# Everything after the local layers as two pairs of batches in one written-out order per engine, and the experts' silu from tanh

## The chip, the core and the metric

The kernel runs on one core of one Trainium2 chip. Its engines work side by side, each through its own queue of instructions in program order, and wait for each other by semaphores: TensorE (PE: matrix products; its weight loads are shown as PEld), VectorE (DVE), ScalarE (ACT), GpSimd (POOL), and SyncE (SP), which issues the DMA transfers. The metric is the device time of one execution in microseconds (us).

## What is computed

`x` holds 4 sequences of 256 tokens of 128 numbers, `ctx` as many. Four stages follow one another; each adds a gated attention and a gated FFN of the layernorm of x:

```python
x = x + tanh(g_xattn[0]) * L0_xattn(ln(x), ctx)      # 16 heads
x = x + tanh(g_ffn[0])   * L0_ffn(ln(x))             # 6 layers of local attention (window 32) and FFN
x = x + tanh(g_xattn[1]) * L1_xattn(ln(x), ctx)      # two-way attention, mixed by a sigmoid gate
x = x + tanh(g_ffn[1])   * L1_ffn(ln(x))             # mixture FFN: entmax1.5 gate, gelu
x = x + tanh(g_xattn[2]) * L2_xattn(ln(x), ctx, ctx) # one head, residual, layernorm
x = x + tanh(g_ffn[2])   * L2_ffn(ln(x))             # 8 experts, top two, and a shared expert
x = x + tanh(g_xattn[3]) * L3_xattn(ln(x), ctx)      # 16 heads of 8, softmax over the queries
x = x + tanh(g_ffn[3])   * L3_ffn(ln(x))             # 8 linear experts, softmax over the top two
```

The FFN of stage 2, on which much of the change falls:

```python
scores = softmax(xf @ gate_w.T); idx = top_k(scores + gate_b, 2)     # rw: the scores of these two, else 0
h = silu((xf @ w1 + b1) * (xf @ w3 + b3))            # 8 experts of 176 hidden units
y = sum over experts of rw * (h @ w2 + b2)           # and a shared expert of the same form, ungated
```

## The kernel before

Tokens are kept transposed: x of a batch is 128 x 256, a tile of one PSUM bank is 128 x 512. All numbers are 32-bit, and each product is two matmul instructions in the trace. The batches are b = 0 to 3; a pair is batches (0, 1) or (2, 3).

The first 980 us (the 16-head attention and the six local layers) run in slots of a software pipeline: `pe_cross0`, `pe_local` and their like for ACT, DVE and POOL. The last product of a local query is line 669. What ends the local layers is written out by hand in `pe_drain`, `act_drain`, `dve_drain` and `pool_drain`: the last units, the two-way attention of all four batches (`pe_l1_*`), and the logits of the mixture FFN.

The rest stood in `pe_tail`, `act_tail`, `dve_tail` and `pool_tail` as loops over the batches, one stage behind the other:

- The mixture FFN: products with ctx (lines 2214, 2216), gates, 16-row and 64-row products, gelu; its entmax gate on DVE (`dve_entmax`) for all batches at once.
- The stage-2 attention (`pe_attention`, `act_attention`, `dve_attention`), then layernorm.
- The stage-2 experts. The 9 x 176 hidden units are 13 tiles of 128 rows (the last of 48). For each tile i and batch b, TensorE makes the two up products w1, w3 (lines 2311, 2312) into one bank; ACT copies the third half with its bias (line 2502); DVE multiplies the two (`dve_products2`, line 2644); ACT applies silu (line 2496); DVE multiplies by the gate row of each hidden unit's expert (line 2722); TensorE adds the down product (line 2327), LAG2 = 3 tiles and one behind the ups. The gate rows come out of TensorE too: a 32-row product of 512 columns, a selection matrix by the turned gates (line 2339), one for each pair: pair 0's gates lie in rows 0 to 31 of `gate_turned`, pair 1's in rows 32 to 63.
- Layernorm and queries of stage 3 (line 2355), then its attention in 32 units of half a batch's eight heads: scores (line 2369, 32-row products), the largest of each row on DVE (line 2737), exp on ACT (line 2526) with the sum read behind it, the weighted values (line 2385). Three pairs of banks go round for the scores.
- The last FFN: y of stage 3 (line 2390; DVE lines 2750, 2752), layernorm, logits, gates, then for each 128 tokens eight experts in one 128 x 1024 product (line 2207) and eight adds on DVE (line 2794, 64 in all), and the output DMA.

`pe_idle` (line 780) issues short products of constants in waits. `preload_act_table_set` loads the tables of ACT's functions, a load for each change of set. POOL ends with the key masks of stage 3 (lines 2817, 2820). SP loads the weights of stages 2 and 3 (3525.5 KB) once the last local residual is there, and those of the last stage (713 KB) once the fourth stage-2 residual is there (`l2x_done` at 4).

Of the kernel before, what the change touches and what calls it, by code (L numbers as in the profile page):

```python
# [15 lines left out]
P = 128  # L16
# [66 lines left out]
def repeat(ap, n):  # L83
# [29 lines left out]
    "m2_logits", "m2_scored", "m2_least", "m2_exped", "m2_gate", "m2_turned", "m2_gt", "m2_rows",  # L113
    "m2_made", "m2_third", "m2_prod", "m2_silu", "m2_hidden", "m2_w2", "l2f_done",
    "v3_zeroed", "k3_masked", "s3_made", "s3_least", "s3_exped", "s3_v", "s3_o", "s3_kept",
# [5 lines left out]
class Memory:  # L121
    def __init__(self, stack, nc):
# [61 lines left out]
        windows, turned, keys, spare = 1024, 12288, 22272, 26880  # L184
        free, kept = windows + 2560 - 1024, 7168
        self.l1_heads = [heads(spare, keys), heads(turned, turned + half), heads(free, free + half), heads(kept, kept + half)]
        self.l1_v = [cols(i, BANK) for i in (keys + half, turned + 2 * half, free + 2 * half, kept + 2 * half)]
        self.found = [cols(i, BANK) for i in (windows, turned + 2 * half + BANK, free + 2 * half + BANK, kept + 2 * half + BANK)]
        self.l1_ln = [cols(i, BANK) for i in (windows + BANK, windows + 1024, free + 2 * half + 2 * BANK, kept + 2 * half + 2 * BANK)]
# [12 lines left out]
        self.s3_least = [small[:, 512 + 4 * i:516 + 4 * i] for i in range(4)]  # L202
        self.s3_total = [small[:, 528 + 8 * i:536 + 8 * i] for i in range(4)]
        self.s3_over = [small[:, 560 + 8 * i:568 + 8 * i] for i in range(4)]
        self.s3_bq = small[:, 592:593]
        self.router = [small[:, 768 + 128 * i:896 + 128 * i] for i in range(10)]
        self.gate_turned = part(0, 4096 + RING2 * N, 2 * N)
# [763 lines left out]
def pe_l1f_logits(e, s, m, b):  # L971
    for t in range(NT):
        made = e.matmul(m.bank[2 * b][:, t * E1:(t + 1) * E1], m.xn[b][:, t * P:(t + 1) * P], m.W(7, "proj"),
                        start=True, stop=True, skip_group_check=True)
    made.then_inc(s["m1_logits"], 1)


def pe_drain(e, s, m):
    e.wait_ge(s["xn_scaled"], 22)
    pe_end_last_gate(e, s, m, m.bank[FB], 21)  # L980
    e.wait_ge(s["q_products"], 96)
    pe_end_centre(e, s, m, m.bank[QB], m.x[0])
    e.wait_ge(s["masked"], 93)
    e.wait_ge(s["k_kept"], 94)
    pe_end_scores(e, s, m, 93)
    pe_end_turn_query(e, s, m, 94)
# [1061 lines left out]
SCALE1 = D ** -0.5  # L2048
SCALE3 = DH3 ** -0.5


class Count:
    def __init__(self):
        self.n = 0
# [995 lines left out]
```

## Time and profile before

| | |
|---|---|
| median of the runs | 1325.53 us (1325.2 to 1325.86) |
| the profiled execution | 1326.77 us, its span 1324.6 us |
| TensorE's mean clock in it | 0.984 of full speed |
| busy over the span | PE 1237.9 us (93%), DVE 972.1 (73%), ACT 929.5 (70%), POOL 744.5 (56%) |
| last local query product to the end | 978.8 to 1324.6 us, 345.8 us |

In the rows below, busy time is that of an engine's instructions; register, branch, semaphore and DMA-issuing instructions are not counted. "L2339" is line 2339 of the kernel; "out<-in" names the buffers (banks is PSUM, arena, slot, xn and small are SBUF); the sizes are partitions by elements. Ends of matmuls are modelled, so the starts of two neighbours tell more than their durations. PEclk is the clock that TensorE was granted, as a share of full speed.

### The profile page before, as it was taken

The page shows a single profiled execution, that of the slowest core. Times are in us where ns is not written, and L with a number is a line of the kernel's source. Part 1 is how long each engine was busy: PE and PEld are TensorE (multiplying, and loading weights), DVE is VectorE, ACT ScalarE, POOL GpSimd, SP SyncE. Part 2 cuts the span into 40 slices and gives each one's busy share as a digit, 9 for nine tenths or more (in the row PEclk, how much of TensorE's full clock was granted, in tenths as well). Part 3 has the DMA queues.
Part 4 walks back from the last instruction along what each step waited for, and adds up shares of the span by engine and source line. Part 5 has one row for each costly group of instructions (what it writes and reads, how often), then busy time and mean ns, then how long its engine had stood idle before and what let it go on. Part 6 is the DMA issues. An engine that isn't in the chain of part 4 may idle for free.

```text
span 1324.6 us, 44972 instructions
## 1 busy us (share of the span) xinstructions
PE 1237.9 (93%) x18002; PEld 888.6 (67%) x18002; DVE 972.1 (73%) x2472; ACT 929.5 (70%) x2301; POOL 744.5 (56%) x753
## 2 busy tenths in 40 slices
PE   6999968999999999999999999999999989999887
PEld 4777735676777677767776777677768867775543
DVE  3666657888888788888887888888885645654766
ACT  5777745677777677777776777777778857644980
POOL 3444438888888788777878777888872041000000
PEclk9999998999999999999999999999999979999998
DMA  5000023222224322332233223422230200000000
GB/s 205 1 2 1 1 104 71 69 63 58 63 60 125 81 62 62 103 99 62 62 100 101 63 63 80 127 57 64 71 84 3 110 1 23 1 0 1 1 1 17
DMA packets 68319, 76.95 MB, mean 58 GB/s; under 512 B 14864, under 2 KB 62992, under 8 KB 67600
## 3 DMA queue, kind: packets, MB, share of 16 engines
q1 hardware_dynamic: 68112, 74.07, 20.9%
q8 instruction: 144, 2.36, 0.8%
q14 instruction: 63, 0.52, 0.1%
HBM read 26.31 MB, written 0.52 MB: 20 GB/s over the span
## 4 chain that ended last, share of the span: by engine, by line
PE 43%; ACT 21%; DVE 20%; issue 11%; POOL 4%; DMA 0%; SPq 0%; DVEq 0%; ACTq 0%; POOLq 0%
ACT slot L2526 4%; PE banks L770 3%; PE banks L384 3%; PE banks L755 2%; DVE arena L1566 2%; DVE small L1574 2%; DVE arena L1565 2%; DVE small L1575 2%; PE banks L413 2%; PE banks L398 2%; DVE arena L1567 2%; DVE arena L1587 2%; PE banks L2327 2%; PE banks L2311 2%; ACT arena L1176 2%
## 5 line engine op out<-in xcount | busy, mean ns | idle before, releaser
L1947 POOL TENSOR_TENSOR arena<-arena,small 128x512 f32<-128x512 f32 x93 | 97.0, 1043 | 140.5 <-DVE small L1589 140.5
L1199 ACT ACTIVATE arena<-banks 128x512 f32<-128x512 f32 x94 | 56.2, 598 | 139.8 <-PE banks L706 139.6
L1565 DVE TENSOR_TENSOR arena<-banks,rotary 128x512 f32<-128x512 f32 x192 | 131.7, 686 | 29.5 <-ACT arena L1169 17.7
L1922 POOL TENSOR_TENSOR arena<-arena 128x512 f32<-128x512 f32 x96 | 122.5, 1276 | 34.7 <-DVE arena L1567 34.7
L1927 POOL TENSOR_TENSOR arena<-arena 128x512 f32<-128x512 f32 x95 | 121.2, 1276 | 0.4 <-DVE arena L1567 0.4
L755 PE MATMUL banks<-arena 64*64 64x32 f32 x5824 | 107.0, 221 | 12.6 <-issue 6.7
L556 POOL TENSOR_TENSOR arena<-arena,small 128x512 f32<-128x512 f32 x64 | 66.5, 1040 | 86.6 <-DVE small L490 86.6
L755 PEld LDWEIGHTS banks<-arena 64*64 64x64 f32 x5824 | 95.6, 135 | 23.4 <-ACT arena L1221 9.5
L669 PE MATMUL banks<-slot,z 128*128 128x512 f32 x192 | 101.2, 609 | 7.1 <-DVE arena L1567 3.6
L1934 POOL TENSOR_TENSOR arena<-arena,small 128x512 f32<-128x512 f32 x95 | 99.4, 1046 | 1.0 <-ACT small L1209 0.8
L1941 POOL TENSOR_TENSOR arena<-arena,small 128x512 f32<-128x512 f32 x95 | 99.0, 1042 | 0.0
L689 PE MATMUL banks<-slot,z 128*128 128x512 f32 x192 | 98.3, 594 | 0.0
L678 PE MATMUL banks<-slot,z 128*128 128x512 f32 x192 | 98.0, 592 | 0.0
L770 PE MATMUL banks<-arena,slot 128*128 128x128 f32 x720 | 97.8, 279 | 0.0
L1953 POOL TENSOR_TENSOR arena<-arena,small 128x512 f32<-128x512 f32 x91 | 94.8, 1042 | 0.0
L436 ACT ACTIVATE arena<-arena,small 128x256 f32<-128x256 f32 x128 | 63.7, 499 | 40.0 <-DVE small L519 40.0
L698 PEld LDWEIGHTS banks<-constants,arena 128*128 128x128 f32 x376 | 42.3, 143 | 71.1 <-issue 70.2
L770 PEld LDWEIGHTS banks<-arena,slot 128*128 128x128 f32 x720 | 87.7, 192 | 0.5
L728 PE MATMUL banks<-arena 64*32 64x64 f32 x5952 | 81.2, 225 | 0.5 <-issue 0.5
L1606 DVE TENSOR_TENSOR z<-z,banks 64x128 f32<-64x128 f32 x90 | 24.9, 277 | 74.6 <-PE banks L770 74.6
L1567 DVE TENSOR_TENSOR arena<-banks,rotary 128x256 f32<-128x256 f32 x192 | 79.5, 414 | 0.0
L1566 DVE TENSOR_TENSOR arena<-banks,rotary 128x256 f32<-128x256 f32 x192 | 79.5, 414 | 0.0
(399 smaller groups left out, 3340.0 us busy)
## 6 DMA issues: line engine op xcount, KB each, us to landing
arena<-arena SPq DMA_DIRECT2D x576, 64.0 KB, 2.0
slot<-in_pack_dram SPq DMA_DIRECT2D x28, 339.5 KB, 3.5
arena<-arena SPq DMA_DIRECT2D x288, 32.0 KB, 1.9
slot<-in_pack_dram SPq DMA_DIRECT2D x2, 2713.5 KB, 16.9
slot<-in_pack_dram SPq DMA_DIRECT2D x1, 3525.5 KB
slot<-in_pack_dram SPq DMA_DIRECT2D x1, 2316.5 KB
slot<-in_pack_dram SPq DMA_DIRECT2D x4, 337.0 KB, 3.5
slot<-in_pack_dram SPq DMA_DIRECT2D x7, 158.0 KB, 2.6
```

The lines of the kernel that those rows point to most:

```text
L669: e.matmul(m.bank[QB], m.zs[b][:, t * P:(t + 1) * P], m.W(stage, "Wqkv")[:, half * BANK:(half + 1) * BANK], start=True, stop=True, skip_gr ...
L678: e.matmul(m.bank[KB], m.zs[b][:, t * P:(t + 1) * P], m.W(stage, "Wqkv")[:, at:at + BANK], start=True, stop=True, skip_group_check=True).t ...
L689: e.matmul(m.bank[VB], m.zs[b][:, t * P:(t + 1) * P], m.W(stage, "Wqkv")[:, at:at + BANK], start=True, stop=True, skip_group_check=True).t ...
L755: made = e.matmul(m.bank[PB if x else VB][y * DH:(y + 1) * DH, to:to + WINDOW], v[rows, i, k, :], pT[rows, at:at + WINDOW], start=True, st ...
L770: made = e.matmul(m.bank[S0][:, N:N + P], wo[:, c * D:(c + 1) * D], oT[:, k * P:(k + 1) * P], start=(k == 0), stop=(k == UP - 1), skip_gro ...
L1565: e.tensor_tensor(rot, made, cos, ALU.mult)
L1566: e.tensor_tensor(sinp[:, :, 0:mid], made[:, :, mid:DH], sin[:, :, 0:mid], ALU.mult)
L1567: e.tensor_tensor(sinp[:, :, mid:DH], made[:, :, 0:mid], sin[:, :, mid:DH], ALU.mult).then_inc(s["k_products"] if k else s["q_products"], 1)
L1922: e.tensor_tensor(m.rot_q[u % ROTS], m.rot_q[u % ROTS], m.sin_q[u % 2], ALU.add).then_inc(s["q_added"], 1)
L1927: e.tensor_tensor(m.rot_k[u % ROTS], m.rot_k[u % ROTS], m.sin_k[u % 2], ALU.add).then_inc(s["k_added"], 1)
L1934: e.tensor_tensor(q, q, stretch(m.local_small[u % 4][:, 0:UH], DH), ALU.mult).then_inc(s["q_rotated"], 1)
L1941: e.tensor_tensor(k, k, stretch(m.local_small[u % 4][:, UH:2 * UH], DH), ALU.mult).then_inc(s["k_rotated"], 1)
```

## The change

From the last local query product on, the loops over four batches are gone. Every engine has one order written out by hand (`pe_drain`, `act_drain`, `dve_drain`, `pool_drain` of the new kernel; `pe_tail` and its like no longer exist), made of small functions for one batch or pair, with a wait in front of each that needs one. Pair 0 goes ahead: its two-way attention ends first and its mixture FFN starts while batches 2 and 3 are still in theirs; the up products of pair 0's experts are mixed with pair 1's mixture FFN and stage-2 attention; pair 1's experts follow, with pair 0's stage-3 layernorm and queries among their downs. The 32 stage-3 units go batch by batch with changes between batches 0 to 3; the last FFN's gates, base and adds are done per pair, 20 of the 64 adds ahead of pair 1's gates.

Silu is now h/2 (tanh(h/2) + 1): ACT's tanh with scale 0.5 into a buffer of its own, DVE's (tanh + 1) times the gate row, and a product with h on POOL; the factor one half is in the gates. `preload_act_table_set` is called 26 times behind the last local layer's own loads, where it was called 12 times. Entmax and the top two are taken per pair, with half the columns in twice as many instructions. The gate rows are one product per pair and tile, 26 in all, in 18 places; the base product (b2 by gates) is done in two halves. `pe_idle` is no longer called there. `gate_turned` lies at the end of slot 1 and begins as 0.5 everywhere; the weights of stage 3 lie in other columns. Stage 3's scores use several pairs of banks, for some units two in turn and for others three.

From the last local query product to the first stage-3 score TensorE's products are otherwise the same; 14 down products and 8 of 256 columns of stage 3's layernorm and queries, ahead of that score before, stand behind it now. TensorE's order has 1698 rows where it had 1651, DVE's 2295 for 2173, ACT's 1786 for 1770, POOL's 634 for 629, SP's 516 as before.

The core of the diff:

```diff
-                e.matmul(m.bank[5 + 2 * pair][0:HT2_ROWS[i], :], pick[rows, i, 0:HT2_ROWS[i]], m.gate_turned[rows, :],
-                         start=True, stop=True, skip_group_check=True).then_inc(s["m2_rows"], 1)
...
+def pe_l2f_rows(e, s, m, bank, pair, i):
+    rows, pick = slice(32 * pair, 32 * pair + 32), split(m.W(8, "pick"), HT2)
+    e.matmul(bank[0:HT2_ROWS[i], :], pick[rows, i, 0:HT2_ROWS[i]], m.gate_turned[rows, :], start=True, stop=True,
+             skip_group_check=True).then_inc(s["m2_rows"], 1)
...
-    e.preload_act_table_set("silu_and_others")
...
-                e.activation(hidden2(m, b, i - 1), hidden2(m, b, i - 1), ACT.Silu).then_inc(s["m2_silu"], 1)
...
+def act_l2f_tanh(e, s, m, b, i):
+    e.activation(half_tanh(m, b, i), hidden2(m, b, i), ACT.Tanh, scale=0.5).then_inc(s["m2_tanh"], 1)
...
-            e.tensor_tensor(hidden, hidden, weights2(m, b)[0:HT2_ROWS[i - LAG2], :], ALU.mult).then_inc(s["m2_hidden"], 1)
...
+def dve_l2f_gated(e, s, m, bank, b, i):
+    tanh = half_tanh(m, b, i)
+    e.scalar_tensor_tensor(out=tanh, in0=tanh, scalar=1.0, in1=bank[0:HT2_ROWS[i], b % 2 * N:(b % 2 + 1) * N], op0=ALU.add,
+                           op1=ALU.mult).then_inc(s["m2_prod"], 1)
...
+def pool_l2f_hidden(e, s, m, b, i):
+    hidden = hidden2(m, b, i)
+    e.tensor_tensor(hidden, hidden, half_tanh(m, b, i), ALU.mult).then_inc(s["m2_hidden"], 1)
...
+    pe_l1f_gates(e, s, m, m.bank[PB], 1)
+    e.wait_ge(s["ln_out"], 45)
+    pe_l2f_up(e, s, m, m.bank[VB], 1, 0)
```

TensorE in the middle of the experts, before: ups of all four batches (lines 2311, 2312), four downs of an earlier tile (2327), both pairs' gate rows (2339), ups again.

```order
L2311 MATMUL banks<-xn,slot 128x256
L2312 MATMUL banks<-xn,slot 128x256
L2327 MATMUL banks<-arena,slot 128x256 x4
L2339 MATMUL banks<-arena,slot 128x512 x2
L2311 MATMUL banks<-xn,slot 128x256
L2312 MATMUL banks<-xn,slot 128x256
```

TensorE in the new order, where pair 0's first gate rows (line 1084) stand among its ups (1090, 1091) and its neighbours are the turning (1049) and the values (1056) of pair 1's stage-2 attention:

```order
L1084 MATMUL banks<-slot 128x512 x2
L1090 MATMUL banks<-xn,slot 128x256
L1091 MATMUL banks<-xn,slot 128x256
L1049 MATMUL banks<-constants,arena 128x128 x4
L1084 MATMUL banks<-slot 128x512
L1090 MATMUL banks<-xn,slot 128x256
L1091 MATMUL banks<-xn,slot 128x256
L1056 MATMUL banks<-arena 128x256 x2
```

The two neighbouring row products of the old order were of two pairs; here the two that stand together are two tiles of one pair, and a change of form comes more often.

ScalarE at the start of the experts, before: the router's exp (line 2484), one table load, then copies of the third (2502) and silu (2496) in turn.

```order
L2484 ACTIVATE small<-small 128x64
L2485 ACT_TABLE_LOAD
L2502 ACTIVATE arena<-banks,slot 128x256 x4
L2496 ACTIVATE arena<-arena 128x256
L2502 ACTIVATE arena<-banks,slot 128x256
```

ScalarE in the new order at its first tanh (line 2155), with pair 1's gelu (2116), the router's exp of pair 0 (2142) and roots and exps of layernorms (2036, 2038) around the thirds (2151):

```order
L2432 ACT_TABLE_LOAD
L2116 ACTIVATE arena<-banks 128x512 x4
L2151 ACTIVATE arena<-banks,slot 128x256
L2155 ACTIVATE arena<-arena 128x256
L2151 ACTIVATE arena<-banks,slot 128x256
L2155 ACTIVATE arena<-arena 128x256
L2446 ACT_TABLE_LOAD
L2142 ACTIVATE small<-small 128x32
```

The thirds and tanhs of one pair now stand between gelus, exps and roots of the other, with a table load at each change.

TensorE at the start of stage 3, before: the queries (line 2355), three units of scores (2369) in a row, fillers (780), then scores and values (2385) in turn.

```order
L2355 MATMUL banks<-xn,slot 128x256 x3
L2369 MATMUL banks<-arena 128x256 x12
L780 MATMUL banks<-constants 128x128 x16
L2369 MATMUL banks<-arena 128x256 x8
L2385 MATMUL banks<-slot,arena 32x256 x8
```

TensorE at the same place now, with scores in line 1118, downs of pair 1's experts in 1096, layernorm in 882 and a query in 1109:

```order
L1118 MATMUL banks<-arena 128x256 x4
L882 MATMUL banks<-arena,constants 128x256
L1096 MATMUL banks<-arena,slot 128x256 x3
L1118 MATMUL banks<-arena 128x256 x4
L1096 MATMUL banks<-arena,slot 128x256 x2
L1118 MATMUL banks<-arena 128x256 x4
L1109 MATMUL banks<-xn,slot 128x256
L1096 MATMUL banks<-arena,slot 128x256
```

The first eight units of stage 3 now stand among the last downs of pair 1, one unit at a time; the values come from the fifth unit on.

## Rows read from the trace of the kernel before

**Rows 1.** busy us (x instructions) of PE, PEld, DVE, ACT, POOL; PEclk; DMA, by stage

```profile
978.80:1064.40 85.60, 80.61 (x1036) 68.00 (x1034) 56.61 (x132) 66.63 (x154) 20.34 (x21) 0.99 0.16 56
1064.40:1122.50 58.10, 52.77 (x291) 40.63 (x291) 30.26 (x112) 37.22 (x94) 21.27 (x25) 0.90 0.04 13
1122.50:1211.40 88.90, 86.37 (x379) 61.74 (x379) 47.67 (x142) 44.12 (x111) 0.00 (x0) 1.00 0.00 1
1211.40:1218.50 7.10, 6.44 (x24) 3.89 (x24) 2.66 (x7) 5.63 (x15) 0.00 (x0) 1.00 0.01 2
1218.50:1280.40 61.90, 52.26 (x529) 32.25 (x528) 42.86 (x62) 59.77 (x260) 0.00 (x0) 1.00 0.01 1
1280.40:1303.70 23.30, 21.87 (x102) 14.52 (x103) 9.76 (x48) 6.82 (x19) 0.00 (x0) 0.78 0.00 1
1303.70:1324.60 20.90, 13.20 (x28) 5.01 (x26) 17.92 (x64) 0.85 (x3) 0.00 (x0) 0.86 0.09 26
```

**Rows 2.** timeline, bridge to stage 3: start us, us, engine, line, operation [idle before]

```profile
1218.54 2.00 PE L2369 MATMUL banks<-arena 32*128 32x256 f32 x24
...
1221.06 0.47 ACT L2526 ACTIVATE slot<-banks,small 128x256 f32<-128x256 f32 x1 [1.93 <-DVE small L2737]
```

**Rows 3.** timeline of TensorE, one tile of the stage-2 experts

```profile
1158.05 1.13 PE L2339 MATMUL banks<-arena,slot 32*128 32x512 f32 x4
1159.11 0.70 PE L2311 MATMUL banks<-xn,slot 128*128 128x256 f32 x2
...
1160.51 0.59 PE L2312 MATMUL banks<-xn,slot 128*128 128x256 f32 x2
1160.94 0.59 PE L2311 MATMUL banks<-xn,slot 128*128 128x256 f32 x2
```

**Rows 4.** timeline of TensorE, start of the mixture stage

```profile
1067.95 1.06 PE L2214 MATMUL banks<-ctx,slot 128*128 128x256 f32 x2
...
1069.65 0.61 PE L2214 MATMUL banks<-ctx,slot 128*128 128x256 f32 x2
```

**Rows 5.** lines of stage-2 experts: busy us, mean ns | idle before

```profile
L2644 DVE SCALAR_TENSOR_TENSOR arena<-banks,slot,arena 128x256 f32<-128x256 f32 x48 | 22.7, 483 | 15.0 <-ACT arena L2502 14.0
...
L2496 ACT ACTIVATE arena<-arena 128x256 f32<-128x256 f32 x48 | 19.5, 406 | 0.0
...
L2722 DVE TENSOR_TENSOR arena<-arena,banks 128x256 f32<-128x256 f32 x48 | 17.0, 416 | 22.0 <-PE banks L2339 22.0
```

**Rows 6.** lines of POOL, 978.8 to 1122.5

```profile
L2820 POOL TENSOR_TENSOR arena<-arena,slot 128x256 f32<-128x256 f32 x4 | 2.9, 724 | 0.0
```

**Rows 7.** lines of ACT, table loads from 978.8 on, first and last of 12

```profile
L1402 ACT ACT_TABLE_LOAD x1 | 1.3, 1283 | 0.0
...
L2504 ACT ACT_TABLE_LOAD x1 | 1.3, 1283 | 0.0
```

**Rows 8.** timeline of ACT around one table load

```profile
1057.51 0.47 ACT L1387 ACTIVATE arena<-banks,small 128x256 f32<-128x256 f32 x1 [0.48 <-PE banks L967]
1058.00 1.28 ACT L1538 ACT_TABLE_LOAD   x1
1059.30 0.47 ACT L1333 ACTIVATE arena<-banks,eps 128x256 f32<-128x256 f32 x1
```

**Rows 9.** lines of stage-3 attention

```profile
L2526 ACT ACTIVATE slot<-banks,small 128x256 f32<-128x256 f32 x128 | 58.7, 536 | 2.0 <-DVE small L2737 1.9
L2737 DVE TENSOR_REDUCE small<-banks 128x4 f32<-128x1024 f32 x32 | 37.6, 1217 | 2.1 <-PE banks L2369 1.9
...
L2369 PE MATMUL banks<-arena 32*128 32x256 f32 x256 | 34.4, 398 | 6.5 <-ACT slot L2526 6.5
```

**Rows 10.** timeline of DVE, the adds of the last FFN

```profile
1303.71 18.96 DVE L2794 SCALAR_TENSOR_TENSOR arena<-banks,small,arena 128x128 f32<-128x128 f32 x64 [6.55 <-ACT arena L2541]
```

**Rows 11.** DMA of 1000 to 1324: GB/s in 40 slices; a load, us to landing

```profile
GB/s 5 2 3 0 73 375 0 0 3 1 0 2 0 0 77 15 0 1 3 0 0 2 0 0 0 1 2 1 2 0 2 3 0 2 1 0 2 1 32 32
...
slot<-in_pack_dram SPq DMA_DIRECT2D x1, 713.0 KB, 4.0
```

More of the change, by code:

```diff
@@ new lines, in pe_l1f_turn, with pe_l1f_gates @@
+def pe_l1f_turn(e, s, m, bank, pair):
+    for i in range(2 * NT):
+        made = e.transpose(bank[0:E1, i * P:(i + 1) * P], routed(m, 7, pair)[:, i * E1:(i + 1) * E1], m.ident)
+    made.then_inc(s["m1_turned"], 1)
+def pe_l1f_gates(e, s, m, bank, pair):
+    aT = gates1_turned(m, pair)
+    for c in range(2):
+        for h in range(2):
+            made = e.matmul(bank[R1 * h:R1 * (h + 1), c * N:(c + 1) * N], m.W(7, ("C1", "C2")[c])[0:E1, :],
+                            aT[:, h * N:(h + 1) * N], start=True, stop=True, skip_group_check=True)
+    made.then_inc(s["m1_made"], 1)
@@ new lines, in pe_l1f_in, with pe_l1f_out @@
+def pe_l1f_in(e, s, m, bank, pair):
+    for h in range(2):
+        made = e.matmul(bank[R1 * h:R1 * (h + 1), 0:N], m.W(7, "Win1"), m.xn[2 * pair + h], start=True, stop=True,
+                        skip_group_check=True)
+    made.then_inc(s["m1_made"], 1)
+def pe_l1f_out(e, s, m, banks, pair, half):
+    z1 = hidden1(m, pair)[0]
+    for o in range(2 * half, 2 * half + 2):
+        for h in range(2):
+            rows = slice(R1 * h, R1 * (h + 1))
+            made = e.matmul(banks[h][:, o % 2 * N:(o % 2 + 1) * N], m.W(7, "Wout1")[rows, o * P:(o + 1) * P], z1[rows, :],
+                            start=True, stop=True, skip_group_check=True)
+    made.then_inc(s["m1_h"], 1)
@@ new lines, in pe_l1f_second, with pe_l1f_last @@
+def pe_l1f_second(e, s, m, bank, pair, half):
+    for o in range(2 * half, 2 * half + 2):
+        for h in range(2):
+            made = e.matmul(bank[R1 * h:R1 * (h + 1), 0:N], m.W(7, "Win2")[:, o * R1:(o + 1) * R1],
+                            m.t_v[2 * pair + h][:, o * N:(o + 1) * N], start=(o == 0), stop=(o == 3), skip_group_check=True)
+    made.then_inc(s["m1_w2"], 1)
+def pe_l1f_last(e, s, m, banks, pair):
+    z2 = hidden1(m, pair)[1]
+    for h in range(2):
+        rows = slice(R1 * h, R1 * (h + 1))
+        made = e.matmul(banks[h][:, 0:N], m.W(7, "Wout2")[rows, :], z2[rows, :], start=True, stop=True, skip_group_check=True)
+    made.then_inc(s["m1_out"], 1)
@@ new lines, in pe_l2_kv, with pe_l2_query @@
+def pe_l2_kv(e, s, m, bank, b):
+    e.matmul(bank[:, 0:N], m.W(7, "Wk"), m.ctx[b], start=True, stop=True, skip_group_check=True)
+    for t in range(NT):
+        made = e.matmul(bank[:, N + t * P:N + (t + 1) * P], m.ctx[b][:, t * P:(t + 1) * P], m.W(7, "Wv"), start=True, stop=True,
+                        skip_group_check=True)
+    made.then_inc(s["p_made"], 1)
+def pe_l2_query(e, s, m, bank, b):
+    e.matmul(bank[:, 0:N], m.W(7, "Wq"), m.xn[b], start=True, stop=True, skip_group_check=True).then_inc(s["p_made"], 1)
@@ new lines, in act_l2_query, with act_l2_exp @@
+def act_l2_query(e, s, m, bank, b):
+    e.activation(m.t_kT[b][:, 0:N], bank[:, 0:N], ACT.Identity, bias=m.W(7, "bq")).then_inc(s["p_kept_act"], 1)
+def act_l2_exp(e, s, m, bank, b):
+    least, total = m.t_small[b][:, 0:2], m.t_small[b][:, 2:4]
+    for t in range(NT):
+        made = e.activation(m.t_w[b][:, t * N:(t + 1) * N], bank[:, t * N:(t + 1) * N], ACT.Exp, bias=least[:, t:t + 1],
+                            scale=SCALE1, accum_out=total[:, t:t + 1])
+    made.then_inc(s["at_exped"], 1)
@@ L1551, in dve_products @@
+    e.wait_ge(s["m3_based"], 4)
+    act_l3f_base(e, s, m, m.bank[QB], 1)
 def dve_products(e, s, m, u, k):
```

3468 lines of the change are left out of this document (2385 added, 1083 removed).

## Prediction

> **What bounds the kernel now.** I read the table by stage first [rows 1]. Its seven stretches cover everything from the end of the last local query product (978.8 us) to the end of the span, 345.8 us, and that is all the change touches. TensorE (PE) is the engine to watch. In the first stretch (end of the local layers, then the two-way attention of all four batches) it is busy 80.61 of 85.60 us. In the second (mixture FFN and the stage-2 attention, each over four batches) it is busy 52.77 of 58.10 at a mean clock of 0.90. In the third, the stage-2 experts, it is busy 86.37 of 88.90 with VectorE (DVE) at 47.67 and ScalarE (ACT) at 44.12: that stage is TensorE's alone. After it comes a 7.1 us bridge of layernorm and queries to the first stage-3 score at 1218.54. The fifth stretch, stage-3 attention, is ScalarE's: 59.77 of 61.90. In the last two, 44.2 us, nothing runs steadily; the stages of four batches stand one behind the other, and the clock falls to 0.78.
>
> Two marks cut the stretch for the sum: the first score at 1218.54 and the first exponential at 1221.06 [rows 2]. So before = 239.7 (last query product to first score) + 2.5 (first score to first exponential) + 59.4 (to the last exponential, 1280.4) + 44.2 (to the end) = 345.8.
>
> **Gate rows on TensorE.** For each of 13 expert tiles the old loop copies the gate rows of both pairs to the partitions by two neighbouring 32-row products of 512 columns (L2339), one per half of the partitions. The tile timeline [rows 3] shows four instructions starting at 1158.05 and the next stage's product at 1159.11: 1.06 us for both pairs. A 256-column product starts 0.43 after its neighbour (1160.51, 1160.94), so 512 columns alone are 0.86, and two would be 1.72 if they ran one after the other: the pair runs mostly side by side. With about 0.1 us lost on each side of the 32-row stretch, a tile pays some 1.25, 13 tiles 16. In the new order there are 26 row products, each for one pair, and the neighbouring ones share partitions, so none has a partner. At 0.86 each this is 22.4, and 18 short stretches at 0.2 to 0.4 of entering and leaving make 26 to 30: **+10 to +14**, and the base product done in two halves adds two of 0.86, so +12 to +16. If they overlapped with the full products around them it would be 0 to +2. I take +14, as the nearest row is one of the same form.
>
> **What leaves the first part.** The order moves 14 down products and 8 layernorm and query products behind the first score: 22 x 0.43 = -9.5. The nine filler calls go: -2 (9 x 0.22, half a 256-column product). The half clock costs: at 1067.95 the two products of a ctx projection take 1.06, at 1069.65 0.61 [rows 4]; the mean of 0.90 over 58.1 us is 58.1 x 0.10 / 0.5 = 11.6 us at half rate, and half of that, 5.8, is lost. In the new order the other pair's products stand in those waits, so I take -4 of it (bounds 0 and -5.8).
>
> Busy TensorE in the first four stretches is 80.61 + 52.77 + 86.37 + 6.44 = 226.2. After: 226.2 + 14 - 9.5 - 2 - 4 = 224.7. The remaining 13.5 us of 239.7 are idle. Of these, 5.0 stand in the first stretch, whose local part keeps its chain; the others (5.3, 2.5, 0.7) are waits that the other pair's work can fill half: 8.5 / 2 = 4.3 stay. So **239.7 becomes 224.7 + 5.0 + 4.3 = 234**. Its bounds: 220 if the gate rows cost nothing more, 245 if another engine ties it (rival B).
>
> **Silu from tanh.** Before, per tile and batch, ScalarE does third (L2502) and silu (L2496, 406 ns), DVE the product (483) and the gate (416) [rows 5]. After, tanh takes silu's place at the same size and place of operands (406 again; nothing gained or lost but what the function itself may cost); DVE's gate becomes (tanh + 1) x rows, the form of the product: 483, +0.07 x 52 = 3.5; GpSimd (POOL) multiplies once more, 52 times at 0.724 by the row of the same shape [rows 6] = 37.6, on an engine that now does 0.00 in the stage [rows 1]. All three lie beside TensorE's stage; the added 0.7 us per tile only delays the downs, which stand several tiles behind the ups. If that cover failed, only the last tile's 0.7 + 0.5 would show.
>
> What tanh is for is the tables. The old kernel loads 12 from 978.8 on [rows 7], one for silu and one behind it; the new one has 26, since pair 0's tanh is mixed with pair 1's gelu, exp and square roots. A load takes 1.28 us: +14 x 1.28 = 18 us on ScalarE. Its busy time in the first four stretches is 66.63 + 37.22 + 44.12 + 5.63 = 153.6; with the loads, and some 5 for softmax and entmax steps done per pair, 177, and 190 if each instruction is charged its whole mean without overlap. That is under TensorE's 225, so I let it be hidden, but it is the term I trust least (rival B). Around the load at 1058.00 the rows show 0.49 from the start of the 0.47 us instruction ahead to the load, and 1.30 from the load to the next instruction [rows 8]: nothing beside the load itself. The Trainium skill, "ScalarE: Activation LUTs", What ACT_TABLE_LOAD costs, puts a drain of about 1.38 us beside a load of 1.28. An estimate by that page is 26 x 1.38 = 36 us more on ScalarE, which would then be level with TensorE and not under it; no such gap stands in the rows, so the sum goes by them.
>
> **Stage-3 attention.** Its 32 units on ScalarE are 128 exponentials of 536 ns with their accumulator reads [rows 9] in 59.4 us. Now 14 more ScalarE instructions than before stand between the first and the last exponential (layernorm squares and roots of pair 1 and of the last FFN, queries): at up to 0.47 each (the layernorm root of [rows 8]), 6.6. The old stretch loses little to waits; in it TensorE waits 6.5 us for ScalarE to free PSUM. Now the 14 downs stand among the first eight units, each with a change of form, and several units have two score buffers and not three. Nothing (0) if ScalarE's queue is always fed, and 14 x 0.43 + 4 = 10 if all of it shows; I take 6, the middle, near the 6.5 that now stands the other way round. 59.4 + 6.6 + 6 = **72** (66 to 76). DVE's 32 maxima are 1.217 each, 37.6 [rows 9], well under.
>
> **The end.** Before: 23.3 us from last exponential to first add, 18.96 for the 64 adds, 1.9 behind [rows 10]. The 23.3 hold y, layernorm, gates of four batches, with a wait of 6.55 ahead of the first add. Now pair 0's gates and 20 adds are done before pair 1's gates, and only batch 3 stands behind the last exponential. Its chain is as deep but narrower: between half (11.7) and all (23.3); I take 16. Then 44 adds at 18.96 / 64 = 0.296, 13.0, and 1.9: **31** (27 to 38), 13 less.
>
> **Queues and loads.** On SP the 3.5 MB load keeps its wait for the last local residual; in the DMA slices (40 over 324 us, 8.1 each) its bytes end with the sixth [rows 11], at 1049, and by the TensorE instructions ahead of its first reader that stands some 20 us later: hidden. The 713 KB load of 4.0 us still waits for the fourth stage-2 residual; its first reader on DVE stands about 22 instructions behind, some 10 us at 0.48 each: hidden, and 4 at most if not. What POOL had in its queue here (masks) is through before the products come.
>
> **Sum.** 234 + 2.5 + 72 + 31 = 339.5 against 345.8: -6.3. The profiled execution took 1326.8 (span 1324.6 and 2.2 around it), 1.2 over the median of 1325.5; 1325.5 - 6.3 = 1319.2.
>
> **Rivals.**
> A, all gaps are filled: the gate rows cost +6 and not +14, the half clock is all won back (226.2 + 6 - 9.5 - 2 - 5.8 = 215), the idle falls to 6, stage 3 loses nothing (66) and the last chain is short (29): 221 + 2.5 + 66 + 29 = 318.5, 1298. For it: TensorE has 13.5 idle and 5.8 of half clock. Against it: the first stretch's chain is not shortened, and the lost partner is in the order.
>
> B, ScalarE ties the mixed part (the slower side): every up product waits for a PSUM bank that DVE frees after ScalarE's third, and a third that stands behind a table load and four gelus holds all engines. In the first stretch, already mixed, ScalarE reaches 66.63 / 85.60 = 0.78. Its 177 to 190 at 0.78 are 227 to 244, so it begins to decide at 182. At 190: 245 + 2.5 + 72 + 33, 1332. To reach 2% slower, 1352, the first part must be 267: 190 at 0.71. A heavier form of it: if each switch also stood idle for as long as it loads, 26 x 1.28 = 33 more, ScalarE's 223 at 0.78 would be 286, and the time 1373. That is the drain which the page of the Trainium skill named above puts beside a load. Against it stands the row without a gap [rows 8]; I give it 0.04 of B.
>
> C, the change does not do what it says: pair 0's ups do not come earlier, since its own chain (end of x, two-way attention, mixture, stage-2 attention) lasts as long as for four batches. Then the first part is 239.7 + 14 - 9.5 = 244, and 244 + 2.5 + 72 + 31 = 349.5: 1329. Against it: half the columns in each step, and the first up stands before pair 1's mixture in the order.
>
> **How the numbers follow.** Forecast (1303 to 1331) 0.60; A 0.16; B up to 1352 and C together 0.16; B beyond it 0.08. The range is 1296 to 1338: it takes in A's time and most of B and C. Two per cent, about what a measurement of this kernel tells from no change, is 1299 and 1352: faster is A without its upper edge, 0.15; slower 0.08; within 0.77.
>
> **What would show it.** In the profile after: 26 gate-row products about 0.86 apart, not 0.53; 26 table loads of 1.28 with no gap; TensorE over 90% busy in the mixed part, at full clock between the two-way attention and the first exponential; first score near 1212; exponentials over 72 us; 31 from the last one to the end. I am wrong if TensorE waits for ScalarE or DVE by more than 15 us before the first score, if the row products do overlap with others, or if the exponentials hold at 60.

## The result and the profile after

The new kernel takes 1340.94 us in the median (1338.23 to 1343.97) against 1325.53 (1323.2 to 1331.05): 1.0109 times as long, with an interval of 1.0094 to 1.0125. Unchanged, in a second comparison with the kernel before, it was 1.0059 [1.0032, 1.0087] (run after_again below). It is slower by 0.6 to 1.1%, and lies above the forecast's 1319 and above the upper end of its range, 1338. Of the 23 executions of the two comparisons four took 1330.6 to 1332.6 us at a mean clock of 0.984 or 0.985 and the others 1337.7 to 1346.8 at 0.973 to 0.980, and both kept profiles are of the others.

The table by stage of the profile after, cut at the marks that answer to [rows 1, 2]: last local query product, first up product of the experts (pair 0's), first stage-3 score, first exponential, last exponential, first add, end. Columns are as in [rows 1].

```profile
983.61:1106.08 122.47, 111.34 (x1202) 86.69 (x1199) 82.83 (x238) 93.76 (x217) 40.60 (x45) 0.97 0.12 40
1106.08:1229.53 123.45, 123.45 (x468) 79.67 (x467) 59.15 (x174) 75.39 (x161) 34.48 (x48) 0.94 0.02 6
1229.53:1233.05 3.52, 3.52 (x21) 2.61 (x22) 3.32 (x7) 2.97 (x6) 3.46 (x6) 1.00 0.00 0
1233.05:1305.21 72.16, 66.83 (x556) 39.30 (x552) 48.20 (x83) 66.25 (x275) 0.70 (x2) 0.93 0.01 2
1305.21:1311.69 6.48, 6.48 (x43) 3.83 (x42) 3.56 (x18) 2.04 (x7) 0.00 (x0) 1.00 0.00 0
1311.69:1339.20 27.51, 18.42 (x56) 9.06 (x54) 21.80 (x88) 3.58 (x9) 0.00 (x0) 0.84 0.07 19
```

The same marks of the unchanged kernel in its second profile, the two stretches up to the first score and the exponentials:

```profile
978.85:1103.23 124.38, 113.13 (x1202) 87.21 (x1199) 82.92 (x238) 93.88 (x217) 41.13 (x45) 0.96 0.11 39
1103.23:1228.16 124.93, 124.93 (x469) 79.59 (x467) 59.10 (x174) 75.34 (x161) 34.01 (x48) 0.93 0.02 6
...
1231.68:1302.91 71.23, 65.71 (x556) 38.50 (x552) 48.12 (x83) 66.27 (x275) 0.69 (x2) 0.95 0.01 2
```

| stretch (us) | before | forecast | after | after, second profile |
|---|---|---|---|---|
| last query product to first up | 143.7 | | 122.5 | 124.4 |
| first up to first score | 96.0 | | 123.5 | 124.9 |
| the two together | 239.7 | 234 | 245.9 | 249.3 |
| first score to first exponential | 2.5 | 2.5 | 3.5 | 3.5 |
| exponentials | 59.4 | 72 | 72.2 | 71.2 |
| last exponential to end | 44.2 | 31 | 34.0 | 33.9 |
| sum | 345.8 | 339.5 | 355.6 | 358.0 |

The change acts on 345.8 us and makes 355.6 to 358.0 of them, 10 to 12 more. The profiled span of after grows by 4.8 more (1339.2 for 1324.6), because its last query product comes at 983.6 and not at 978.8. Up to there TensorE's work is the same, and in all the profiles of this study the mark lies between 978.5 and 989.4: that is the spread of single executions.

Three things stand in these rows. Pair 0's first up comes 21 us sooner after the last query product than the old first up did. From there to the first score TensorE (PE) has not one idle moment: 123.45 busy of 123.45, and 124.93 of 124.93. And in this fully busy stretch its clock is 0.94 and 0.93, where the old experts had 1.00 [rows 1]. The timeline of TensorE shows where the clock goes (start, duration, line, operation):

```profile
1124.36 1.98 PE L1084 MATMUL banks<-slot 32*128 32x512 f32 x4
1126.27 0.70 PE L882 MATMUL banks<-arena,constants 128*128 128x256 f32 x2
1126.90 1.98 PE L1084 MATMUL banks<-slot 32*128 32x512 f32 x4
1128.81 0.94 PE L1090 MATMUL banks<-xn,slot 128*128 128x256 f32 x2
1129.54 1.06 PE L1091 MATMUL banks<-xn,slot 128*128 128x256 f32 x2
1130.39 1.06 PE L1049 MATMUL banks<-constants,arena 128*128 128x128 f32 x4
1131.38 2.07 PE L1084 MATMUL banks<-slot 32*128 32x512 f32 x2
...
1141.27 1.12 PE L1084 MATMUL banks<-slot 32*128 32x512 f32 x2
1142.32 0.70 PE L1035 MATMUL banks<-xn,slot 128*128 128x256 f32 x2
1142.86 0.59 PE L882 MATMUL banks<-arena,constants 128*128 128x256 f32 x2
...
1195.83 3.70 PE L1084 MATMUL banks<-slot 32*128 32x512 f32 x8
1199.46 0.70 PE L1090 MATMUL banks<-xn,slot 128*128 128x256 f32 x2
...
1217.54 3.82 PE L1084 MATMUL banks<-slot 32*128 32x512 f32 x8
1221.30 1.22 PE L1090 MATMUL banks<-xn,slot 128*128 128x256 f32 x2
```

Four row products without a partner stand in 1124.36 to 1128.81 with one 256-column product among them. Behind them a 256-column product takes 1.06 and a row product 2.07, about twice the 0.59 of [rows 3] and the 1.12 at 1141.27: half clock, 1.2 GHz (granted 0.50 from 1130 to 1138), which lasts here to about 1138.8. In between no engine is waited for. The same fall stands behind the same four products in all three kept profiles of this order with 32-row products (after, after_again, and e3_tables_twice below). Of the two later groups of four neighbours in after, the one that ends at 1221.30 is followed by half clock again, the one that ends at 1199.46 is not.

### The profile page after: what moved, and what is told of

It reads as the page before. It is cut to its first block, busy times and chain, and to the rows that moved or that the text cites. A ratio compares the mean times of both kernels' runs of the same rounds, so it can differ in the third digit from the quotient of the medians.

```text
span 1339.2 us, 44859 instructions
## 1 busy us (share of the span) xinstructions
PE 1261.2 (94%) x17956; PEld 886.8 (66%) x17956; DVE 983.1 (73%) x2513; ACT 953.4 (71%) x2319; POOL 783.0 (58%) x805
## 4 chain that ended last, share of the span: by engine, by line
PE 49%; DVE 19%; ACT 17%; issue 10%; POOL 4%; DMA 0%; SPq 0%; DVEq 0%; ACTq 0%; POOLq 0%
PE banks L769 3%; PE banks L383 2%; DVE arena L2846 2%; DVE arena L2847 2%; PE banks L1118 2%; DVE small L2855 2%; PE banks L1090 2%; PE banks L754 2%; PE banks L412 2%; DVE arena L2848 2%; PE banks L1084 2%; DVE small L2856 2%; PE banks L397 2%; DVE arena L2868 2%; PE banks L1096 2%
## 5 line engine op out<-in xcount | busy, mean ns | idle before, releaser
L668 PE MATMUL banks<-slot,z 128*128 128x512 f32 x192 | 102.5, 616 | 6.8 <-DVE z L2936 3.4
L688 PE MATMUL banks<-slot,z 128*128 128x512 f32 x192 | 100.5, 606 | 0.0
L677 PE MATMUL banks<-slot,z 128*128 128x512 f32 x192 | 99.5, 600 | 0.2 <-DVE arena L2848 0.2
L4158 POOL TENSOR_TENSOR arena<-arena 128x256 f32<-128x256 f32 (+1 forms) x52 | 37.0, 736 | 89.0 <-DVE arena L3244 89.0
L2847 DVE TENSOR_TENSOR arena<-banks,rotary 128x256 f32<-128x256 f32 x192 | 79.5, 414 | 0.0
## 6 DMA issues: line engine op xcount, KB each, us to landing
slot<-in_pack_dram SPq DMA_DIRECT2D x28, 339.5 KB, 3.4
```

What stands on the lines that cost most here:

```text
L668: e.matmul(m.bank[QB], m.zs[b][:, t * P:(t + 1) * P], m.W(stage, "Wqkv")[:, half * BANK:(half + 1) * BANK], start=True, stop=True, skip_gr ...
L677: e.matmul(m.bank[KB], m.zs[b][:, t * P:(t + 1) * P], m.W(stage, "Wqkv")[:, at:at + BANK], start=True, stop=True, skip_group_check=True).t ...
L688: e.matmul(m.bank[VB], m.zs[b][:, t * P:(t + 1) * P], m.W(stage, "Wqkv")[:, at:at + BANK], start=True, stop=True, skip_group_check=True).t ...
L2847: e.tensor_tensor(sinp[:, :, 0:mid], made[:, :, mid:DH], sin[:, :, 0:mid], ALU.mult)
```

## The experiments

**Gate rows over all 128 partitions.** The theory: lone 32-row products cost time of their own and bring the clock down behind them. Each pair gets its own gate tensor, its gates in rows 0 to 31 and zeros below, so that the product with the selection matrix goes over 128 rows; the base product is widened in the same way. Columns, count and order stay.

```diff
-    rows, pick = slice(32 * pair, 32 * pair + 32), split(m.W(8, "pick"), HT2)
-    e.matmul(bank[0:HT2_ROWS[i], :], pick[rows, i, 0:HT2_ROWS[i]], m.gate_turned[rows, :], start=True, stop=True,
+    pick = split(m.W(8, "pick"), HT2)
+    e.matmul(bank[0:HT2_ROWS[i], :], pick[:, i, 0:HT2_ROWS[i]], m.gate_turned[pair], start=True, stop=True,
```

> The changed kernel, but the gate-row and base products read all 128 rows of a gate tensor of their own per pair (zero outside the pair's 32 rows), so that no 32-row product stands in the experts. The same 512 columns each, the same order. Theory 1 (the lone 32-row gate rows cost TensorE their own time, a loss at each entry and exit, and full clock behind them): 30 products at 0.86 with nothing around them are about 8 us less, and the clock stays full between the first up product and the first stage-3 score, 5 to 7 us more; together 10 to 14 us faster than the changed kernel, about 1328 us. Theory 2 (ScalarE with its table loads holds the part): at most 2 us faster. Theory 3 (waits in the pair's own chain): at most 3 us faster, with the same time of the first up product.

> The same kernel as e1_full_rows, beside the two others on one chip: faster than the changed kernel by 5 to 12 us, level with the kernel before within 0.5%. Its profile gives a second reading of the stretch from first up product to first stage-3 score (113 us in the first, 124 in the changed kernel) and of the exponentials (76.6).

> e1_full_rows once more beside e7_few_fill, with more rounds: within 0.4% of the kernel before (1.0018 and 1.0013 so far), its part from the last local query product to the first stage-3 score 233 to 238 us and its exponentials near 76 us.

Measured: 1332.77, 1330.91 and 1333.68 us, or 1.0018 [0.9998, 1.0038], 1.0013 [0.9985, 1.0041] and 1.0034 [1.0005, 1.0063] of the kernel before. On the chip of the first, the new kernel unchanged took 1339.15. First up to first score is 113.1, 110.5 and 110.5 us in the three profiles, where it was 123.5 and 124.9. The table by stage of the third, the two stretches to the first score and the exponentials:

```profile
987.21:1109.87 122.66, 111.14 (x1200) 86.49 (x1199) 82.84 (x238) 93.76 (x217) 39.99 (x44) 0.97 0.12 40
1109.87:1220.39 110.52, 110.52 (x469) 78.16 (x467) 58.89 (x174) 75.05 (x161) 34.59 (x49) 1.00 0.02 7
...
1223.91:1295.11 71.20, 65.68 (x556) 38.47 (x552) 48.09 (x83) 66.26 (x275) 0.69 (x2) 0.95 0.01 1
```

Its timeline at the place that was shown of after:

```profile
1128.06 1.88 PE L1087 MATMUL banks<-gate_turned,slot 128*128 128x512 f32 x4
1129.78 0.59 PE L886 MATMUL banks<-arena,constants 128*128 128x256 f32 x2
1130.21 1.88 PE L1087 MATMUL banks<-gate_turned,slot 128*128 128x512 f32 x4
1131.92 0.59 PE L1093 MATMUL banks<-xn,slot 128*128 128x256 f32 x2
```

The products behind the four rows now take 0.59, the clock of the stretch is 1.00 (0.98 in the first run, where half clock had begun ahead of the first up), and two row products take 1.72 from start to start instead of 1.91. So 10 to 14 us leave the stretch: about 7 by the clock (0.06 x 123.45), about 4 by the 26 row products themselves (26.6 us in after, 22.9 here, from start to start in the timelines), the rest by their neighbours, which no longer lose about 0.1 on each side. The two kernels with fillers below have the same rows and agree: 111.9 and 110.5 us at 0.99 and 1.00. In none of these five profiles does half clock stand behind the first four row products. The whole time falls by half as much, 6.4 us, where 10 to 14 were expected. One part of the rest is in the rows: in the first two of these profiles the exponentials took 76.6 and 76.0 at a clock of 0.87 and 0.89, in the third 71.2 at 0.95.

**Short fillers in stage 3.** Is it the short waits of TensorE in stage 3 that cost the clock there? 128-column products of constants stand ahead of the score units, 14 in one kernel, 7 in the other, both on top of the edit above. The 14 open new sums in banks that hold running ones, so that kernel's stage-3 output is changed.

```diff
+    pe_fill(e, m, m.bank[QB])
     e.wait_ge(s["s3_exped"], 12)
     pe_l3_scores(e, s, m, m.banks[:, S0 * BANK:(S1 + 1) * BANK], 2, 2)
```

> The changed kernel with 128-row gate rows (as in e1_full_rows) and, ahead of 14 of the 32 stage-3 score units, one short product of constants (0.22 us) into unused columns of a bank. In the profile of e1_full_rows the clock falls to half twice among those units (granted clock 0.87 over the 76.6 us of exponentials, 1.00 over the 59.4 us of the kernel before). If the short waits of TensorE for ScalarE there let the clock fall and the fall is what the stretch loses: exponentials over 72 us or less and 3 to 4 us faster than e1_full_rows, about 1329 us. If ScalarE alone sets the stretch: no change. If TensorE is the limit there even at full clock: 1 to 3 us slower.

> 128-row gate rows as in e1_full_rows, and seven short products of constants (0.22 us each, into columns of a bank that nothing reads, without opening a new sum) ahead of the units in the middle of stage 3 where the clock fell in its two profiles. With 14 of them the granted clock over the exponentials was 0.98 and the stretch 74.7 us, against 76.6 and 76.0. If the clock is what the stretch loses: seven cost half as much as 14 and hold it as well, 72 to 73 us, 2 to 4 us faster than e1_third. If TensorE's own work is the limit there: 75 us or more and no gain.

Measured: 1333.93 us, 1.0039 [1.0013, 1.0064], and 1343.09 us, 1.0089 [1.0056, 1.0123]. The row of the exponentials with 14 fillers:

```profile
1223.14:1297.83 74.69, 71.26 (x584) 42.93 (x580) 47.96 (x83) 66.42 (x275) 0.68 (x1) 0.98 0.01 1
```

and with 7:

```profile
1221.44:1306.38 84.94, 79.45 (x570) 45.18 (x566) 48.24 (x83) 66.91 (x275) 0.69 (x2) 0.82 0.00 1
```

With 14 the clock was 0.98, with 7 it was 0.82, with none 0.87, 0.89 and 0.95. The mean clocks of whole executions are 0.982 to 0.988 with 14, 0.971 to 0.978 with 7, and 0.969 to 0.986 with none. So the clock was up with 14 fillers and not with 7, and TensorE's idle time in the stretch (3.4 us with 14, 5.5 with 7, 4.6 to 5.5 with none) does not put the clocks in order: that the short waits alone set it is not borne out. Nor is the clock all that the stretch loses: 74.7 us at 0.98 is longer than 71.2 at 0.95. What sets the clock in stage 3 stays open.

**The pairing alone, in the old order.** The kernel before, with two downs between the row products of the two pairs, so that neither has a partner (in the first of the 13 tiles, which has no downs yet, the two still stand together).

```diff
+        for pair in range(2):
+            i = step - LAG2 - 1
...
-                for b in range(B):
+                for b in (2 * pair, 2 * pair + 1):
```

> The kernel before, with one edit: in each expert tile the two pairs' gate-row products no longer stand side by side, two downs stand between them. Theory 1: each tile pays the pair's 1.25 us twice, 13 x 1.25 = 16 us on an engine that is busy 97% there: about 1341 us, more if the clock falls too. Rival (row products overlap with the full products around them, or slack takes them up): under 3 us, about 1327 us.

Measured: 1342.34 us, 1.0092 [1.0067, 1.0117]. The expert stage, first up to first score:

```profile
1129.91:1238.17 108.26, 107.38 (x402) 67.90 (x402) 51.46 (x147) 49.81 (x126) 0.00 (x0) 1.00 0.00 1
```

and one tile in its timeline:

```profile
1159.36 1.12 PE L2339 MATMUL banks<-arena,slot 32*128 32x512 f32 x2
1160.41 1.13 PE L2328 MATMUL banks<-arena,slot 128*128 128x256 f32 x4
1161.47 1.12 PE L2339 MATMUL banks<-arena,slot 32*128 32x512 f32 x2
1162.52 0.70 PE L2311 MATMUL banks<-xn,slot 128*128 128x256 f32 x2
```

Each lone product takes 1.05 to the next start, as much as the pair took together [rows 3]. The stage grows from 96.0 to 108.3 us: +12.3. TensorE's busy time in it grows by 14.6 (107.38 for 92.8), near 12 x 1.25 = 15 for a second lone product with its entering and leaving in 12 tiles, and 2.3 of that fills time that was idle. The lost partner alone is worth 0.9%. The clock stays at 1.00 here, where the lone products stand singly, with two downs or more between them.

**The form of the product alone.** The kernel before with every gate-row product issued three times, once as 32 rows (twelve instructions in a bunch per tile), once as 128 rows with zeros, the base product with them. Stage, order and counts are the same in both.

```diff
+                for again in range(3):
+                    made = e.matmul(m.bank[5 + 2 * pair][0:HT2_ROWS[i], :], pick[rows, i, 0:HT2_ROWS[i]],
+                                    m.gate_turned[rows, :], start=True, stop=True, skip_group_check=True)
+                made.then_inc(s["m2_rows"], 1)
```

> The kernel before in its old order, each gate-row product issued three times in a row (same result), so that each expert tile holds six 32-row products together instead of two, in a stage where TensorE never stands idle. At full clock a tile grows by four products of 0.86, 3.4 us, and 13 tiles by 45. Theory 1 (a bunch of 32-row products, most of them alone, lets the clock fall though TensorE stays busy): the granted clock of the stage, 1.00 before, falls below 0.9 with TensorE busy throughout, and the stage grows by 60 us or more. Rival (the clock falls only where TensorE has stood idle): it stays 1.00 and the stage grows by 40 to 50.

> The same as e8_rows32_thrice, but the gate-row and base products read all 128 rows of one gate tensor per pair (zero outside the pair's rows): the same columns, as many products, no 32-row form. No two of them can stand side by side, so at full clock a tile is 6 x 0.86 = 5.2 us where it was 1.25: 13 tiles grow by 51. Theory 1: the clock stays 1.00 in the stage, which grows by 48 to 53, less than in e8_rows32_thrice although it does not share the array. Rival: the same clock in both, and this one the longer.

One execution each: 1376.8 and 1377.24 us, beside 1329.33. The expert stage with 32 rows:

```profile
1123.27:1270.08 146.81, 145.97 (x506) 94.75 (x505) 51.51 (x147) 49.90 (x126) 0.00 (x0) 0.87 0.00 1
```

and with 128 rows:

```profile
1123.50:1269.00 145.50, 144.62 (x507) 91.66 (x506) 51.44 (x147) 49.72 (x126) 0.00 (x0) 1.00 0.00 1
```

The timeline of the first behind one bunch:

```profile
1183.45 4.16 PE L2340 MATMUL banks<-arena,slot 32*128 32x512 f32 x12
1187.55 1.22 PE L2311 MATMUL banks<-xn,slot 128*128 128x256 f32 x2
1188.56 1.06 PE L2312 MATMUL banks<-xn,slot 128*128 128x256 f32 x2
```

This is the clean comparison: TensorE is idle for 0.84 and 0.88 us of the stage, the two differ in the rows of the gate-row and base products alone, and the clock is 0.87 against 1.00. Half clock begins at the end of 8 of the 13 bunches; the other five, of the same products, leave the clock at full. At full clock a bunch takes 3.74 us where the six 128-row products take 5.15, since the neighbours of two pairs run side by side, and still the stage is no shorter: 0.13 x 146.8 = 19 us go to the clock. I had expected it at 60 us or more over the old 96.0 and it grew by 50.8; the 128-row one grew by 49.5.

**The table loads.** Rival B: ScalarE (ACT) with its 26 loads ties TensorE. 14 of them are preceded by a load of another set.

```diff
+    e.preload_act_table_set("exp_and_others")
     e.preload_act_table_set("gelu_and_others")
```

> The changed kernel with each of the 14 table loads from the first expert tiles to the first stage-3 exponential made twice (another set first, then the one wanted): 14 x 1.28 = 18 us more on ScalarE in the part where it is mixed with the other pair. Theory 1 (TensorE's own work is the limit there): under 3 us slower than the changed kernel, about 1342 us. Theory 2 (ScalarE ties the part): 10 to 18 us slower, about 1351 to 1359 us.

> The changed kernel as it is, on the same chip as the other three: about 1341 us. Its second profile shows how much of the difference to the kernel before lies ahead of the last local query product, where the two programs are alike (4.8 us in the first pair of profiles): if that is chance of one execution it will be another number here, between -3 and +6; if it belongs to the program, again near 4.8. The part behind it is expected at 355 us, as in the first.

Measured: 1343.47 us, 1.0096 [1.0077, 1.0116], beside the unchanged kernel's 1339.15 on the same chip: 4.3 us more. Its table by stage:

```profile
982.91:1104.94 122.03, 111.01 (x1200) 86.47 (x1199) 82.82 (x238) 93.87 (x217) 40.41 (x44) 0.97 0.12 40
1104.94:1231.53 126.59, 124.33 (x469) 78.95 (x467) 58.88 (x174) 90.98 (x174) 34.66 (x49) 0.95 0.02 6
```

ScalarE is busy 15.7 us more before the first score (184.85 for 169.15), and the two stretches together last 248.6 us, between the 245.9 and the 249.3 of the unchanged kernel. 16 us of further work on ScalarE show at most as the 2.3 us that TensorE is idle in the second (126.59 less 124.33, where it had none); the loads are hidden. The 4.3 us are more than the 3 expected, but the intervals of the two kernels overlap (1.0077 to 1.0116, 1.0032 to 1.0087). Of them 1.3 stand between first score and first exponential (4.8 for 3.5), the others are not placed. The load in after, in ScalarE's timeline:

```profile
1112.89 0.42 ACT L2155 ACTIVATE arena<-arena 128x256 f32<-128x256 f32 x1
1113.33 1.28 ACT L2446 ACT_TABLE_LOAD   x1
1114.62 0.23 ACT L2142 ACTIVATE small<-small 128x32 f32<-128x32 f32 x1
```

The load starts 0.44 behind the start of the 0.42 us instruction ahead of it, and the next instruction starts 1.29 behind the load, as in [rows 8]. The drain of about 1.38 us that the Trainium skill, "ScalarE: Activation LUTs", What ACT_TABLE_LOAD costs, puts beside a load does not stand in these rows.

**Silu from tanh alone, in the old order.** ScalarE's tanh, DVE's (tanh + 1) x rows and POOL's product put into the kernel before.

```diff
-                e.activation(hidden2(m, b, i - 1), hidden2(m, b, i - 1), ACT.Silu).then_inc(s["m2_silu"], 1)
+                e.activation(half_tanh(m, b, i - 1), hidden2(m, b, i - 1), ACT.Tanh, scale=0.5).then_inc(s["m2_silu"], 1)
...
+            e.tensor_tensor(hidden, hidden, half_tanh(m, b, i), ALU.mult).then_inc(s["m2_hidden"], 1)
```

> The kernel before in its old order, with silu made as the change makes it: tanh of half the argument on ScalarE into a buffer of its own, (tanh + 1) times the gate row on DVE, a product on GpSimd, the base in two halves. No other part of the change. My theory (that part lies beside TensorE's stage): the base's added halves and the last tile's added product, 1 to 2 us, so within 3 us of the kernel before. Rival (GpSimd's product in the chain of each tile delays the downs, or slows DVE by sharing SBUF): 5 us slower or more, the stage of 88.9 us longer by that.

Measured: 1341.68 us, 1.0101 [1.0071, 1.0132]; I had expected 3 us at most. The expert stage up to 1200 and from there to the first score:

```profile
1123.68:1200.00 76.32, 76.09 (x336) 56.02 (x337) 41.13 (x122) 43.13 (x111) 25.07 (x36) 1.00 0.00 1
1200.00:1234.10 34.10, 27.97 (x73) 15.33 (x71) 9.25 (x25) 6.78 (x16) 11.07 (x16) 0.70 0.00 1
```

and of the kernel before in the same cut:

```profile
1122.54:1200.00 77.46, 76.66 (x341) 56.39 (x341) 42.48 (x126) 44.12 (x111) 0.00 (x0) 1.00 0.00 1
1200.00:1218.54 18.54, 16.16 (x63) 9.19 (x61) 7.83 (x21) 5.63 (x15) 0.00 (x0) 1.00 0.01 1
```

Up to 1200 nothing differs. Then the ups run out, and the last tiles show their chain, row product, DVE, POOL, down:

```profile
1199.76 1.13 PE L2345 MATMUL banks<-slot 32*128 32x512 f32 x4
1202.28 3.68 PE L2332 MATMUL banks<-arena,slot 128*128 128x256 f32 x8 [1.39 <-POOL arena L2841]
...
1208.40 3.53 PE L2332 MATMUL banks<-arena,slot 128*128 128x256 f32 x8 [1.39 <-POOL arena L2841]
```

In the kernel before the same place reads:

```profile
1196.79 1.13 PE L2339 MATMUL banks<-arena,slot 32*128 32x512 f32 x4
1198.49 1.99 PE L2327 MATMUL banks<-arena,slot 128*128 128x256 f32 x8 [0.58 <-DVE arena L2722]
```

Each set of downs waits 1.39 for POOL where it waited 0.58 for DVE, TensorE idles 6.1 us for 2.4, and the clock of these 34 us is 0.70 for 1.00. So of the 15.6 us that this stretch is longer, 3.8 are idle time and 11.8 busy time, most of it by the lower clock (0.30 x 34.1 = 10). In the new order pair 1's last downs stand among stage 3's first scores, and there the chain doesn't show: TensorE is busy in every moment up to the first score.

## Why the prediction was wrong

- **Pair 0 goes ahead: right.** First up 122.5 and 124.4 us after the last query product, before 143.7. Rival C falls.
- **Gate rows, +14: right in kind, about 2 too small.** The 26 lone products take 26.6 us from start to start, the base 3.8, and 18 stretches of entering and leaving at about 0.21 another 3.8: 34.2, of which 1.0 is half clock (2.00 for the product at 1131.38). Before it was 16.2 for 13 pairs, less the 2.3 that TensorE waits for DVE behind the last four, 1.0 for the base and 13 x 0.2: 17.5. That is some +16 at full clock, the upper end of the term's +12 to +16. A product is 1.02 on the mean and not 0.86, and entering and leaving take less than assumed.
- **"What leaves the first part", its half-clock term of -4 with bounds 0 and -5.8: the step that failed.** The text said that the other pair's products stand in the waits and so keep the clock, and looked for the full clock from the two-way attention to the first exponential. Lost time by the window rows is the share of missing clock times the stretch. Before: 0.01 x 85.6 + 0.10 x 58.1 = 6.7. After: 0.03 x 122.5 + 0.06 x 123.5 = 11.1; in the second profile 13.7. So the term is +4.4 to +7.0 (the clocks have two digits, which leaves about 1 us open). Up to the first up it did go down (6.7 to 3.7, or 5.0); the loss is new, in the fully busy stretch behind lone 32-row products, and with 128-row products it was 2.3 in one profile and 0 in the third, shown above. The bounds allowed only a gain, as the step knew waits as the one cause of a low clock. The row products were priced by their own length, and not by what the products behind them then take. Without this miss the measured 355.6 would be some 347, level with the 345.8 before; the rest of the forecast's gain went by the smaller misses below.
- **The rest of the first part.** TensorE's busy time is 234.8 where 224.7 was forecast: 10.1, of which the clock is 8.4; the other 1.7 is about what the gate rows take over their +14. Idle is 11.1, forecast 9.3: the waits of the first stretch were filled less than by half. 8.4 + 1.7 + 1.8 = 11.9 is the miss of this part (245.9 for 234).
- **Silu from tanh beside TensorE's stage: right for this order.** Its price if the cover failed, "the last tile's 0.7 + 0.5", was far too small: without cover it was 15.6 us of the old order's last tiles (34.1 for 18.5), 3.8 by waits and most of the rest by the lower clock. Table loads hidden, 26 of 1.28 without a gap: right (behind 23 of the 26 the next instruction starts 1.29 after the load's start); rival B falls. DVE's gate takes 417 ns and not the 483 that its form had in [rows 5], and POOL's product 738 for the 724 of [rows 6]. In the lines of after, columns as in [rows 5]:

```profile
L2155 ACT ACTIVATE arena<-arena 128x256 f32<-128x256 f32 x47 | 18.0, 413 | 7.3 <-POOL arena L4158 5.1 <-DVE arena L3238 2.1
L3244 DVE SCALAR_TENSOR_TENSOR arena<-arena,banks 128x256 f32<-128x256 f32 x45 | 18.2, 417 | 21.8 <-PE banks L1084 19.6 <-ACT arena L2155 1.7
L4158 POOL TENSOR_TENSOR arena<-arena 128x256 f32<-128x256 f32 x44 | 31.5, 738 | 86.5 <-DVE arena L3244 86.5
```

- **Exponentials, 72: right in size**, 72.2 and 71.2, with both terms: ScalarE's work is 66.25 (59.4 + 6.6 = 66.0 forecast) and its idle time 5.9 (6 forecast). The 6 was the middle of 0 and 10, and half clock, which the step did not have, stands in the stretch too (0.93 and 0.95); no run separates it from the downs and the buffers that were named. That this term came out is partly luck.
- **First score to first exponential** is 3.5, +1.0. In the timeline of after, DVE has five gate products of 1.85 us together in front of the first maximum, which starts 1.92 behind the score; before it was 1.26. The rest is not placed.
- **The end** is 34.0, 3 over the 31. The clock of its last 27.5 us is 0.84; in two of the runs with 128-row products, where it was 0.92 and 0.93, the end took 31.9. So some 2 of the 3 go with the clock; no run tested it.

The four misses, 11.9 + 1.0 + 0.2 + 3.0, are the 16.1 between 339.5 and 355.6. The gain that the change did bring (pair 0 ahead, a shorter end, 10 us less of it) was worth less than what the lone row products cost in length and clock together with the 12 to 13 us that moved into the exponentials. With full rows the first part lasts 233 to 238 us, about the forecast's 234, but by other terms: the row and base products then add about 9 (22.9 and 3.4 for the 17.5 before) where the sum has 14, and idle time is 11 to 12 where it has 9.3. The kernel is then level with the one before. No version that was run beats it. Rival A falls: the idle time of the first stretch and the 72 us of exponentials stayed.

## What to carry to other kernels

When an order is rewritten, look which instructions ran side by side as neighbours: two 32-row products on different partitions cost one, and an order that parts them pays for each. Where such a product has lost its partner and stands in a bunch, zeros up to 128 rows cost no further columns; here they gave 10 to 14 us in the stretch and about 6 in the whole. A longer chain of engines per tile cost nothing here while other products stood behind it, and its price is to be read from the last tiles, where they run out.

## What the runs showed of the hardware

TensorE's clock fell to its lower level, 1.2 GHz, without any idle time: in after behind 3.8 us of lone 32-row products out of 4.45, and in the threefold kernel at the end of 8 of 13 bunches, one of them 4.1 us long. The same products over 128 rows, in the same stage with as little idle time (145.97 of 146.81 and 144.62 of 145.50 us busy), left it at 1.00. Not every group does it: in after four neighbours of 3.63 us (1195.83 to 1199.46) were followed by full clock and four of 3.76 us (1217.54 to 1221.30) by half. Single 32-row products with full ones between them left it at 1.00 in the old order; in the second profile of after it was 0.50 from 1174.7 to 1177.9, behind five single ones and two neighbours, and in the first profile it was not. What decides between these cases was not found. A lone 32-row product of 512 columns takes 1.05 us to the next start among full products, a pair on two groups of partitions 1.06 [rows 3]. The Trainium skill, "TensorEngine Tiling (Array Packing)", Key Properties, states that tiles of the array work in parallel and that a change of tiling mode drains the engine. The trace agrees with both: a pair takes no longer than a lone product, and a lone product takes 1.05 against the 0.86 of 512 columns over 128 rows, with about 0.1 more in the product on either side (0.54 from 1142.32 to 1142.86, for 0.43).
